# The first mixture's tiles in two lots: 16 full tiles planned from 13 of 16 groups, and the graph stage's end woven into them

## The diff under test

Both stages become one function with common tiles and semaphores, and two blocks inside it. At step 14 the rows that each expert has got from groups 0 to 12 are counted; of these each expert's count is divided by 512 and rounded down, and the first 16 such full tiles, in the order of the experts, are planned in step 15. The second block begins with these 16 tiles. The gated update of group 15 and the routing of groups 14 and 15 are taken from behind the last step and put between the tiles' units on each engine, with half of group 13's sends. Then all rows are counted again, the other 23 tiles are planned (at units 12 to 16), and the places of the results are worked out by 15 pairs of VectorE operations in units 20 to 34, where the before had seven pairs ahead of the first tile. The mixture's PSUM banks are those of the graph stage, used again. The weights are compared with those of four tiles before, as before. 20 sends now stand among the gathers in GpSimd's order.

```diff
-        layer0_gnn(nc, io, x_sb, c)
-        layer0_ffn(nc, io, x_sb, c)
+        layer0(nc, io, x_sb, c)
...
+        EARLY, EARLY_R = 16, NG - 4
...
+        def counts(t, r):
+            t.wait_ge(sg["r_seen"], r + 2)
+            t.matmul(p_back[:, 2 * GB * E:2 * GB * E + E], c["ones"][:, :], seen[:, (r + 1) % 2, :],
+                     start=True, stop=True).then_inc(sg["counts"], 1)
+        def counted(v, n, less):
+            v.wait_ge(sg["counts"], n)
+            v.tensor_scalar(count[:, :], p_back[:, 2 * GB * E:2 * GB * E + E], less, None, ALU.subtract).then_inc(sg["plan"], 1)
+        def share_out(v, at, compare):
+            v.wait_ge(sg["plan"], at)
+            v.tensor_tensor(full[:, :, :], along(count[:, :], [128, E, 16]),
+                            plan[:, P_STEP:P_STEP + 16].unsqueeze(1).to_broadcast([128, E, 16]), compare).then_inc(sg["plan"], 1)
+            v.wait_ge(sg["plan"], at + 1)
+            v.tensor_reduce(tiles[:, :], full[:, :, :], AX.X, ALU.add).then_inc(sg["plan"], 1)
+            v.wait_ge(sg["plan"], at + 2)
+        def plan_early(v):
+            share_out(v, 1, ALU.is_ge)
+            v.tensor_tensor_scan(ends[:, :], plan[:, P_ONE:P_ONE + E], tiles[:, :], 0.0, ALU.mult, ALU.add)
+            v.tensor_scalar(delta[:, :], tiles[:, :], -1.0, None, ALU.mult).then_inc(sg["plan"], 1)
+            v.wait_ge(sg["plan"], 4)
+            v.tensor_scalar(reach[:, 1:E + 1], ends[:, :], float(EARLY), None, ALU.min).then_inc(sg["plan"], 1)
+            v.wait_ge(sg["plan"], 5)
+            v.tensor_tensor(taken[:, 0:E], reach[:, 1:E + 1], reach[:, 0:E], ALU.subtract).then_inc(sg["plan"], 1)
+        def plan_late(v, at):
+            share_out(v, at, ALU.is_gt)
+            v.tensor_tensor(count[:, :], tiles[:, :], taken[:, 0:E], ALU.subtract)
+            v.tensor_tensor(delta[:, :], taken[:, 1:E + 1], tiles[:, :], ALU.subtract).then_inc(sg["plan"], 1)
+            v.wait_ge(sg["plan"], at + 3)
+            v.tensor_tensor_scan(ends[:, :], plan[:, P_ONE:P_ONE + E], count[:, :], 0.0, ALU.mult, ALU.add).then_inc(sg["plan"], 1)
+        def jumps(v):
+            v.tensor_copy(late[:, 1:E + 1], ends[:, :])
+            v.tensor_tensor(by_early[:, 1:E], reach[:, 1:E], taken[:, 0:E - 1], ALU.add)
+            v.scalar_tensor_tensor(from_late[:, :], taken[:, 0:E], float(W), plan[:, P_BASE:P_BASE + E], ALU.mult,
+                                   ALU.add).then_inc(sg["jump"], 1)
+            v.wait_ge(sg["jump"], 1)
+            v.tensor_tensor(by_late[:, :], late[:, 0:E], reach[:, 1:E + 1], ALU.subtract)
+            v.tensor_tensor(by_early[:, 1:E], by_early[:, 1:E], late[:, 0:E - 1], ALU.subtract).then_inc(sg["jump"], 1)
+            v.wait_ge(sg["jump"], 2)
+            v.tensor_scalar(by_late[:, :], by_late[:, :], float(W), float(W * EARLY), ALU.mult, ALU.add)
+            v.tensor_scalar(by_early[:, 1:E], by_early[:, 1:E], float(W), float(-W * EARLY - CAP), ALU.mult,
+                            ALU.add).then_inc(sg["jump"], 1)
+            v.wait_ge(sg["jump"], 3)
+        def owners(v, at, lo, hi):
+            m = hi - lo
+            v.wait_ge(sg["plan"], at)
+            v.tensor_tensor(past[:, 0:m, :], ends[:, :].unsqueeze(1).to_broadcast([128, m, E]),
+                            along(plan[:, P_TILE:P_TILE + m], [128, m, E]), ALU.is_le).then_inc(sg["plan"], 1)
+            v.wait_ge(sg["plan"], at + 1)
+            v.tensor_tensor(past_end[:, 0:m, :], past[:, 0:m, :], delta[:, :].unsqueeze(1).to_broadcast([128, m, E]),
+                            ALU.mult).then_inc(sg["plan"], 1)
+            v.tensor_reduce(owner[:, lo:hi], past[:, 0:m, :], AX.X, ALU.add).then_inc(sg["plan"], 1)
+        def addresses(v, at, lo, hi, start):
+            m, first = hi - lo, max(lo, WR)
+            v.wait_ge(sg["plan"], at)
+            v.tensor_reduce(begin[:, lo:hi], past_end[:, 0:m, :], AX.X, ALU.add)
+            v.tensor_scalar(expert[:, lo:hi], owner[:, lo:hi], E - 1.0, 128.0, ALU.min, ALU.mult).then_inc(sg["plan"], 1)
+            v.wait_ge(sg["plan"], at + 1)
+            v.scalar_tensor_tensor(begin[:, lo:hi], begin[:, lo:hi], start, plan[:, P_TILE:P_TILE + m], ALU.add, ALU.add)
+            v.tensor_scalar(owner[:, lo:hi], owner[:, lo:hi], CAP / GB, plan[:, P_PART:P_PART + 1], ALU.mult, ALU.add)
+            v.tensor_tensor(kept[:, first:hi], expert[:, first:hi], expert[:, first - WR:hi - WR], ALU.is_equal).then_inc(sg["plan"], 1)
+            v.wait_ge(sg["plan"], at + 2)
+            v.scalar_tensor_tensor(x_at[:, lo:hi], begin[:, lo:hi], W / GB, owner[:, lo:hi], ALU.mult, ALU.add).then_inc(sg["x_at"], 1)
+            v.scalar_tensor_tensor(line[:, lo:hi], kept[:, lo:hi], FAR, expert[:, lo:hi], ALU.mult, ALU.add).then_inc(sg["plan"], 1)
+            v.wait_ge(sg["plan"], at + 3)
+            v.tensor_scalar(w_at[:, lo:hi], line[:, lo:hi], plan[:, P_PART:P_PART + 1], None, ALU.add).then_inc(sg["w_at"], 1)
...
+                        if has(g - 2) and k == 14:
+                            positions(t, g - 2, par)
+                            if isinstance(g, int) and g - 2 == EARLY_R:
+                                counts(t, EARLY_R)
...
+                    if isinstance(g, int) and g - 3 == EARLY_R:
+                        plan_early(v)
+                        owners(v, 6, 0, EARLY)
+                    if has(g - 2):
+                        order_experts(v, g - 2)
+                        choose(v, g - 2, par)
+                    if isinstance(g, int) and g - 3 == EARLY_R:
+                        addresses(v, 9, 0, EARLY, 0.0)
+                    if isinstance(g, int) and g - 2 == EARLY_R:
+                        counted(v, 1, float(W))
...
+                    if has(g - 2):
+                        send(p, g - 2, par, 0, 2 * GB if g < NG - 1 else GB)
...
+            p_h, p_y, p_in_T, p_out_T = (p_conv, p_adjT, p_r), (p_z, p_hn), p_s, p_msg
...
+                tile_in(0)
+                transpose_back(t, LAST)
+                for u in range(NU):
+                    hidden(u)
+                    n, k = divmod(u, KH)
+                    if k == 0 and n + 1 < NTILE:
+                        tile_in(n + 1)
+                    if u >= LAG:
+                        out_product(u - LAG)
+                    if k == 1 and n >= 2:
+                        tile_back(n - 2)
+                    if u == 0:
+                        rows_in(t, LAST - 1, 0)
+                    if u == 1:
+                        route_logits(t, LAST - 1)
+                    if u == 3:
+                        positions(t, LAST - 1, 0)
+                    if u == 5:
+                        rows_in(t, LAST, 1)
+                    if u == 6:
+                        route_logits(t, LAST)
+                    if u == 9:
+                        positions(t, LAST, 1)
+                        counts(t, LAST)
+                for u in range(NU - LAG, NU):
+                    out_product(u)
+                tile_back(NTILE - 2)
+                tile_back(NTILE - 1)
...
+                gates(a, LAST)
+                new(a, LAST)
+                route_twin(a, LAST - 1, 0)
+                tile_head(0)
+                for u in range(NU):
+                    n, k = divmod(u, KH)
+                    gelu(u)
+                    if k == 0 and n + 1 < NTILE:
+                        tile_head(n + 1)
+                    head(u)
+                    if u == 0:
+                        route_move(a, LAST - 1)
+                    if u == 3:
+                        route_gate(a, LAST - 1)
+                    if u == 5:
+                        route_move(a, LAST)
+                    if u == 7:
+                        route_twin(a, LAST, 1)
+                    if u == 9:
+                        route_gate(a, LAST)
...
+                def move_late(v, e):
+                    v.wait_ge(sg["moved"], 2 * e)
+                    v.tensor_scalar(moved[:, :], flat, from_late[:, e:e + 1], by_late[:, e:e + 1], ALU.is_ge,
+                                    ALU.mult).then_inc(sg["moved"], 1)
+                    v.wait_ge(sg["moved"], 2 * e + 1)
+                    v.tensor_tensor(change[:, :], change[:, :], moved[:, :], ALU.add).then_inc(sg["moved"], 1)
+                def move_early(v, e):
+                    v.wait_ge(sg["moved"], 2 * (E + e - 1))
+                    v.tensor_scalar(moved[:, :], flat, float(CAP * e), by_early[:, e:e + 1], ALU.is_ge,
+                                    ALU.mult).then_inc(sg["moved"], 1)
+                    v.wait_ge(sg["moved"], 2 * (E + e - 1) + 1)
+                    v.tensor_tensor(change[:, :], change[:, :], moved[:, :], ALU.add).then_inc(sg["moved"], 1)
+                gru_gates(v, LAST)
+                v.memset(change[:, :], 0.0)
+                row_norm(v, LAST - 1, 0)
+                gru_out(v, LAST)
+                tile_rest(0)
+                add_back(v, LAST)
+                v.wait_ge(sg["added"], NG)
```

(218 more changed lines are left out.)

1252 lines of the change are left out of this document (543 added, 709 removed).

## What the kernel has to compute

```python
def _L0_gnn_ref(x, ...):                      # graph block
    xc = transpose(x)                         # features first
    h = relu(bn1(conv1(xc)))                  # 1 tap
    h = bn2(conv2(h))                         # 17 taps
    x_conv = transpose(relu(h + xc))
    s = x @ w_se.T + b_se                     # 3 features
    A = exp(-dist(s)) * mask
    x_nmp = A @ relu(x @ w_msg.T + b_msg)
    gi = concat(x_conv, x_nmp) @ w_ih.T + b_ih
    gh = x @ w_hh.T + b_hh
    r, z = sigmoid(...), sigmoid(...)
    return (1 - z) * tanh(gi_n + r * gh_n) + z * x

def _L0_ffn_ref(x, ...):                      # mixture of 8 experts, 2 per row
    xn = layernorm(x) * gamma + beta
    logits = xn @ Wr + br
    top_vals, top_idx = top_k(logits, 2)
    w_full = softmax(top_vals) at top_idx, 0 elsewhere
    for e in range(8):
        h = gelu(xn @ W1[e] + b1[e])          # 128 -> 256
        y = y + (h @ W2[e] + b2[e]) * w_full[..., e]
    return y

x = x + _L0_gnn_ref(_layernorm(x), adj, ...)
x = x + _L0_ffn_ref(_layernorm(x), ...)
x = x + _L1_gnn_ref(_layernorm(x), adj, ...)  # edge attention
x = x + _L1_ffn_ref(_layernorm(x), ...)       # attention and a second mixture
```

## Baseline

| | before |
|---|---|
| median of the timed runs | 1892.68 us |
| the profiled execution's own time | 1895.89 us |
| its span in the trace | 1894.0 us |
| granted TensorE clock, mean | 0.904 |
| PE busy | 1567.5 us (83%) |
| PEld busy | 1291.3 us (68%) |
| DVE busy | 1352.1 us (71%) |
| ACT busy | 980.7 us (52%) |
| POOL busy | 954.5 us (50%) |

### Its profile

How to read it: one execution, slowest core, us unless ns; L and a number is a source line. 1 busy time by engine, 2 the same in 40 slices (tenths; PEclk the granted TensorE clock), 3 DMA queues, 4 the chain that set the end, 5 groups by cost and what they waited for, 6 DMA issues and landing times. The chain is left out here.

```text
span 1894.0 us, 31406 instructions
## 1 busy us (share of the span) xinstructions
PE 1567.5 (83%) x9011; PEld 1291.3 (68%) x9011; DVE 1352.1 (71%) x3631; ACT 980.7 (52%) x2200; POOL 954.5 (50%) x903
## 2 busy tenths in 40 slices
PE   5899999999717896399999995998988549999980
PEld 3677777777615775288888884777777537777760
DVE  3576676766626777588888885789998537777764
ACT  1323232332205774277777774777777336566650
POOL 1135454453535453766666602477878625455460
PEclk9899999999958998599999997889999569999995
DMA  7856464554106773233333310111212145666738
GB/s 207 247 140 167 109 149 130 128 152 107 48 23 203 227 232 125 51 60 63 63 57 57 59 29 25 30 50 51 57 51 63 37 184 195 199 219 213 243 135 266
DMA packets 141461, 229.76 MB, mean 121 GB/s; under 512 B 22295, under 2 KB 79387, under 8 KB 136231
## 3 DMA queue, kind: packets, MB, share of 16 engines
q1 hardware_dynamic: 102646, 167.31, 31.2%
q0 software_dynamic: 38560, 60.03, 12.1%
q10 hardware_dynamic: 144, 1.11, 0.2%
HBM read 126.62 MB, written 91.53 MB: 115 GB/s over the span
## 5 line engine op out<-in xcount | busy, mean ns | idle before, releaser
L2487 POOL DMA_INDIRECT halves<-f_yr,f_xr x156 | 152.9, 980 | 172.5 <-DVE f_yr L2425 133.8
L787 POOL DMA_INDIRECT rows<-g_row,g_slot_i x128 | 128.6, 1004 | 179.9 <-DVE g_slot_i L660 143.9
L1333 ACT ACTIVATE a_probs<-a_scores,a_top 128x128 f32<-128x128 f32 x512 | 163.8, 392 | 81.6 <-DVE a_top L1428 80.1
L1514 POOL DMA_INDIRECT x_sb<-results,slot_at x112 | 174.0, 1553 | 36.9 <-issue 27.3
L1424 DVE SCALAR_TENSOR_TENSOR a_scores<-a_adj,a_w_edge,a_bank 128x128 f32<-128x128 f32 x512 | 142.9, 341 | 33.4 <-PE a_bank L118 33.3
L116 PE MATMUL f_bank<-f_xt_hi,f_wt 128*128 128x512 f32 x312 | 131.9, 423 | 29.5 <-DMA f_wt<-w_dram 16.7
L2164 POOL DMA_INDIRECT rows<-a_row,a_slot_i x128 | 126.8, 991 | 53.3 <-issue 48.3
L1246 PEld LDWEIGHTS a_bank<-a_v_ones,a_probsT 128*128 128x128 f32 x1024 | 124.3, 192 | 0.1
L118 PE MATMUL f_bank<-f_xt_hi,f_wt 128*128 128x512 f32 x312 | 124.1, 398 | 0.0
L117 PE MATMUL f_bank<-f_xt_lo,f_wt 128*128 128x512 f32 x312 | 123.9, 397 | 0.0
L1246 PE MATMUL a_bank<-a_v_ones,a_probsT 128*128 128x17 f32 x1024 | 123.4, 253 | 0.0
(11 more groups left out here) (388 smaller groups left out, 4781.2 us busy)
## 6 DMA issues: line engine op xcount, KB each, us to landing
f_wt<-w_dram SPq DMA_DIRECT2D x39, 1152.0 KB, 7.1
rows<-vacant SPq DMA_DIRECT2D x128, 260.0 KB, 5.4
f_xr<-rows SPq DMA_DIRECT2D x39, 260.0 KB, 2.8
results<-f_yr SPq DMA_DIRECT2D x39, 256.0 KB, 2.9
w_dram<-g_split SPq DMA_DIRECT2D x32, 288.0 KB, 2.5
a_k_blocks<-a_k_split SPq DMA_DIRECT2D x128, 64.0 KB
a_k_blocks<-a_k_split SPq DMA_DIRECT2D x64, 128.0 KB, 2.5
f_work<-halves SPq DMA_DIRECT2D x16, 512.0 KB, 5.0
```

Source lines behind the costliest of these rows:

```text
L787: p.indirect_dma_start(rows, bass.IndirectOffsetOnAxis(ap=slot_i[:, par, k, b:b + 1], axis=0), row[:, par, b, k, :], None).then_inc(sent[p ...
L1333: i = a.activation(probs[:, u % 2, bass.ts(h, N)], src[:, bass.ts(h, N)], ACT.Exp, bias=top[:, u % 2, h:h + 1])
L1514: p.indirect_dma_start(x_sb[:, GB * g + b, :], None, io["results0"], bass.IndirectOffsetOnAxis(ap=c["slot_at"][:, at:at + 1], axis=0), com ...
L2487: p.indirect_dma_start(halves, bass.IndirectOffsetOnAxis(ap=tile_row(n, b, D + 1, D + 2).bitcast(U32), axis=0), yr[:, n % YR, b, :], None, ...
```

## Measured

Change in run time: -1.0%.

The kernel now takes 1873.66 us, the median of six runs (1867.75 to 1880.86), against 1891.91 us before in six runs. The ratio is 0.9898, 95% interval 0.9877 to 0.992. That is 18 us faster, where 36 us were forecast.

What follows compares the result with a forecast made beforehand. The prediction took a chain of latencies, not an engine, to bound the kernel where the change acts. First product 58 us earlier, less 22 us given back in the mixture, is 36 us gained: 1857 us, range 1840 to 1876 us.

Steps and rivals of the forecast that it cites:

- What was bound by latency: Between graph stage and mixture: a chain of latencies, not an engine, binds; TensorE busy 9 us of 62 from 519 to 581.
- The range: Whole kernel: 1840 to 1876 us should hold the time, around 1857 us.
- The start, forecast 58 us earlier: Mixture's start: first hidden product at about 523 us and not 581.14, 58 us earlier.
- some 5 us for the gates and the change of block: Between graph stage and mixture: added to 6.1 us from first gather to first product.
- What is given back, forecast 22 us: Inside the nearly full mixture: woven work, stalls, table changes and more weight gathers together take back 22 us.
- busy times and free shares: Mixture: woven in roughly 25 us of VectorE work, about 18 us free in 76; 6 us of TensorE; 20 sends.
- stalls of in-order queues: Mixture: come on top of the woven work, within the 22 us, with no size of their own.
- GpSimd's queue: Tiles 4 to 11: sends and two gathers make 5.1 us of GpSimd per tile, against about 4.2 us for a tile.
- A few more: Mixture's second lot of tiles: a few more weight gathers, within the 22 us, not sized separately.
- the way to 1903 us: First 18 tiles: woven waits keep TensorE's clock low, nearly 8 us a tile, 68 us more; slower kernel given 0.03.
- ScalarE's tables: Mixture: table changes between gelu and tanh come on top, within the 22 us, not sized separately.

## Afterwards

### Why the prediction was right in direction and range, and the gain only half the size

- **What was bound by latency.** The forecast said that between the graph stage and the mixture no engine set the time, but a chain: the update of the last group, two routings, 16 sends, their landing, the plan. That was right, and it is the main cause of the gain: from the last gate product to the first hidden product it was 69.7 us, and is 17.9 us, so that the first product comes 52.3 us earlier. With the update and both routings put back ahead of the first tile, and the early plan and the sends among the gathers kept, the first product came 21.9 us later than in the changed kernel and the kernel took 1885.6 us, against 1892.6 us of the kernel before in the runs beside it: early plan and postponed sends bring some 7 us, the weaving of the routing some 12.
- **The range held, but only just.** 1873.66 us lies 2.3 us inside the upper bound of 1876 us, and the gain of 18 us is half of the forecast 36. The direction and the chain were foreseen; the size was not.
- **The start, forecast 58 us earlier, measured 52.3.** The term "some 5 us for the gates and the change of block" was mis-sized. All engines stood from 511.7 to 520.9 us, because GpSimd's drain at the block's end took 10.63 us, and the others wait for it there. In the kernel before this drain took 1.37 us and came behind a wait for all sends. With this drain left out, the gap between the two products was 8.8 us and the mixture ended 7.3 us earlier, but the kernel took 1873.1 us, only 0.6 us less.
- **What is given back, forecast 22 us, measured 33.6.** This is the step that failed. The forecast added up busy times and free shares, named stalls of in-order queues without a size of their own, and put all of it together at 22 us. The first tile gave back 9.6 us: TensorE stood 5.9 of them, since VectorE waited 4.8 us, in the order of its queue, for the rows buffer that the four postponed sends still read. No term of the forecast was a wait for a buffer. With these sends earlier the first tile's output was 14.1 us behind the first product and not 19.0, but by the twelfth tile's output nothing of it was left, and the kernel took 1873.9 us.
- **GpSimd's queue.** The forecast gave 5.1 us of DMA issue to each of tiles 4 to 11. Between weight gathers it was 5.36 us, the mean of six (563.41 to 595.57). From the output of tile 0 to that of tile 11 the changed kernel took 13.7 us more than the one before, and TensorE waited there for weights 11.9 us and not 3.6. With the 16 sends left out it waited 4.7 us, and the same tiles lost 8.5 us and not 13.7. The sends made the weights late; the other 8.5 us are in part TensorE's own time, busy 44.8 us there and 46.6 without the sends, against 41.1 before, and no run divides them further.
- **More weight gathers.** "A few more" were 5, by 2.63 MB. With the weights gathered for all 39 tiles in the kernel before, nine gathers more, tiles 1 to 38 took 7.1 us longer in the one profile, but the kernel only 2.5 us at the medians. So 5 cost an estimated 1 to 4 us, of 6.5 lost behind tile 16. In tiles 12 to 38 TensorE waited 12.6 us for weights and not 7.3; that more gathers are the cause of these waits is not shown.
- **The lower clock.** It was the way to 1903 us, if it lasted for 18 tiles. It lasted for a few products at a time: the first ones from 528.8 to 533 us (those before had it from 581.1 to 586.1), those from 550.8 to 553.4 us after TensorE had stood 5.9 us (granted clock 0.52, products of 0.63 and 0.78 us and not 0.39), and those from 672.8 to 676.0 us after a wait of 2.2 us at tile 27, which took 7.7 us and not 5.0 (granted clock 0.53). The two waits of 2.71 and 2.52 us between 563 and 597 us had no slow product behind them (granted clock 1.00). The Trainium skill's page TensorE: Matmul & The Clock Gate, section The HAM clock gate, says that the gate follows how busy the array has been; the trace agrees in that both later slow stretches came behind a stall, and the two waits without one show that the length of a single stall does not decide it here.
- **ScalarE's tables.** The forecast feared loads between gelu and tanh. There was one load (1.28 us) in the whole mixture, at 527.82 us, as in the kernel before, though both tanh pairs run among the gelus. That term was zero.
- **The change of block behind the mixture** costs 2.6 us more than before (from the last tile's output to the next stage's first transfer 9.2 us, was 6.6), which no term had.
- **Sum.** 52.3 - 9.6 - 13.7 - 1.1 - 6.5 - 2.6 is 18.7 us by the unrounded times, against 18.3 us between the medians. With the drain left out and the sends earlier, the kernel took 1863.8 us: 28.8 us less than the one before in the runs beside it, still short of the forecast 36.

### What to carry to other kernels

A chain of latencies between two stages can be taken out by planning the second from part of the first's results, but the woven work should be placed by its waits and not by its busy time: follow each in-order queue and ask which buffer it will wait for. Count the DMAs of a software queue for each tile and compare them with the tile's time, and read the drains at a block's end, since all engines meet there. Where a later stage is noisy by more than the effect, the mark at the end of the changed stage in the trace shows what the total cannot.

### What the runs showed of the hardware

- GpSimd's drain at the end of the graph block took 10.63 us in all four profiled kernels that have it behind four fresh sends (10,627, 10,625, 10,627 and 10,625 ns), although in the changed kernel no DMA packet moved from 511 us to its end and GpSimd's last operation ended at 511.7 us; in the kernel before, behind a wait for all sends, it took 1.37 us. What it waits for in those last 9 us no run shows. At the four later block ends of the changed kernel GpSimd's drain took 40 to 53 ns and those of the other engines 7 to 19 ns. The Trainium skill's page VectorE: DVE Perf Modes, section The DRAIN you can't avoid, puts the drains of preambles and postambles at about 12 ns on every engine. Of drains at block ends this case's trace shows such short ones on four engines at the four later ends, and at the end of the graph block anything from 7 ns on SyncE to 10.63 us on GpSimd.
- One wait of TensorE for late weights, 2.20 us, was followed by 3.3 us of products at the lower clock (0.63 us and not 0.39), so that a late transfer can cost more than its wait; two longer waits in the same trace, 2.71 and 2.52 us, were not.
- Nine weight gathers of 0.526 MB more, where the DMA engines were busy 72%, cost 0.8 us each in the one profile and 0.3 us each by the medians, and not the 2.3 us that 0.526 MB take at the 232 GB/s of that stretch, an estimate.
